# Expert rows that carry their residual and their token number: scatter back in place of gathers

### What does this kernel compute?

```python
x = x + 0.5 * ffn(layernorm(x))
x = x + mla(layernorm(x))          # 16 heads of 8, plus 32 shared rope columns, causal
x = x + 0.5 * ffn(layernorm(x))    # same weights

def ffn(x):
    x = x + attention(rmsnorm(x))  # latent k/v of 64, rope, causal, 16 heads of 8
    return x + moe(rmsnorm(x))

def moe(x):                        # 4 experts, 128 -> 512 -> 128
    top = argmax(x @ gate_w.T + gate_b)
    return W2[top] @ relu(W1[top] @ x + b1[top]) + b2[top]
```

### What was edited?

- A sorted row has 257 numbers: the normalised row, the residual half x + 0.5 * y, and the token's number. It is put together in `rowbuf` (two buffers), and scattered in one piece.
- Each expert tile computes 0.5 * result + residual, and GpSimd scatters the finished rows straight to their places in `x1_dram` (e1) or `out` (e2), with two indirect DMAs a tile. Rows past an expert's end get a number beyond the bounds, which is left out.
- Gathers, the add after them, the stores of slots and halves, and the last stage are gone; a2 loads `x1_dram` directly.
- The zero fill at the start is gone. In its place, ahead of each expert stage, eight indirect DMAs write zero rows behind the four experts' ends.
- The expert weights are laid out by SyncE, in slots 6 and 11 of batch 0, in eight DMAs, not by ScalarE ahead of everything.
- GpSimd: one scatter in each of the slots 43, 46, 49, 53 (all four in slot 48 before); the root of the layer norm in a slot of its own; the scaling of the routed rows goes to ScalarE.
- The routing chain stands in earlier slots, and more of its links in one slot.

```diff
-ROUTE_AT, ROOT_AT, CHOOSE_AT, RANK_AT, SCATTER_AT = 28, 32, 40, 44, 48
-N_AT, Y_AT = -52, -49
-LAT_AT, LAT_DONE_AT = -47, -41
+HALF_IN_AT, ROUTE_AT, ROOT_AT, SCALE_AT, CHOOSE_AT, RANK_AT = 20, 28, 32, 34, 38, 41
+SCATTER_AT = 43, 46, 49, 53
+LN_ROOT_AT, N_AT, Y_AT = -54, -52, -49
+LAT_AT, LAT_DONE_AT = -47, -44
-WBUFS, TOKBUFS, TURNED, YBUFS = 4, 3, 3, 2
+WBUFS, TOKBUFS, TURNED, YBUFS = 4, 5, 3, 2
+ROW = 2 * D + 1
...
 SP, expert tiles
-                    if j >= TOKBUFS:
-                        wait_alone(sp, s["tT_ready"], s["base"]("tT_ready") + j - TOKBUFS + 1, spare)
-                    sp.dma_start(tok[j % TOKBUFS], place_of(sorted_dram, rows_of(j))).then_inc(s[f"tok_in{j % TOKBUFS}"], 16)
...
-                    sp.dma_start(place_of(sorted_dram, rows_of(n)), yexp[n % YBUFS]).then_inc(s[f"y_out{n % YBUFS}"], 16)
+            wait_alone(sp, tails_set, (1 if s is e1 else 2) * STORE * E * TB, spare)
...
+                if j >= TOKBUFS:
+                    wait_alone(sp, s["y_ready"], s["base"]("y_ready") + 2 * (j - TOKBUFS + 1), spare)
+                sp.dma_start(tok[j % TOKBUFS][:, :, :], place_of(row)).then_inc(s[f"tok_in{j % TOKBUFS}"], 16)
...
 GpSimd, routing batches
-                            for i in range(NT):
-                                last_one = pool.tensor_scalar(n2[:, i, :], yout[:, i, :], ers[:, 0, i:i + 1], None, ALU.mult)
-                            last_one.then_inc(s["n2_ready"], 1)
-                        if now := due(s, t, par, slot, SCATTER_AT):
...
-                            for i in range(NT):
-                                scatter(slots_out[:, i:i + 1], n2[:, i, :]).then_inc(s["scattered"], 16)
+                        for i in range(NT):
+                            if now := due(s, t, par, slot, SCATTER_AT[i]):
...
+                                pool.indirect_dma_start(sorted_dram, bass.IndirectOffsetOnAxis(slots_out[:, i:i + 1], 0),
+                                                        rowbuf[buf][:, i, :], None).then_inc(s["scattered"], 16)
+                    if now := due(s, t, par, slot, LN_ROOT_AT):
...
+        def pool_experts(pool, s):
+
+            begin(pool, s)
+            pool.memset(nothing, 0.0).then_inc(cleared, 1)
+            pool.wait_ge(cleared, CLEARED + (1 if s is e1 else 2))
+            wait_alone(pool, s["plan_link"], s["base"]("plan_link") + 1, spare)
+            for e in range(E):
+                for i in range(TB):
+                    pool.indirect_dma_start(sorted_dram, bass.IndirectOffsetOnAxis(tail[:, e, i:i + 1], 0), nothing, None)\
+                        .then_inc(tails_set, 16)
+            rows = s["dst"].rearrange("b t d -> (b t) d")
+            for j in range(TILES):
+                wait_alone(pool, s["y_ready"], s["base"]("y_ready") + 2 * (j + 1), spare)
+                for i in range(TB):
+                    pool.indirect_dma_start(rows, bass.IndirectOffsetOnAxis(targets[j % YBUFS][:, i:i + 1], 0),
+                                            yexp[j % YBUFS][:, i, :], None, bounds_check=B * T - 1, oob_is_err=False)\
+                        .then_inc(s[f"y_out{j % YBUFS}"], 16)
...
 ScalarE, routing batches
+                            for i in range(NT):
+                                last = act.activation(rowbuf[buf][:, i, 0:D], yout[:, i, :], ACT.Copy, scale=ers[:, 0, i:i + 1])
+                            last.then_inc(s["n2_ready"], 1)
...
 ScalarE, start
-            for name, at, n in (("w1", W1_AT, HID), ("w2", W2_AT, HK * D), ("b1", B1_AT, HK)):
...
-            for n in range(ZERO_DMAS):
...
-                act.dma_start(rows.rearrange("(p k) d -> p (k d)", p=P), flat[1][:, 0:k * D]).then_inc(zeroed, 16)
...
 VectorE, expert tiles
+                dve.tensor_scalar(beyond[:, :], lanes[:, :], rows_left[:, j:j + 1], float(SKIP), ALU.is_ge, ALU.mult)\
+                    .then_inc(s["tile_link"], 1)
+                dve.wait_ge(s["tile_link"], base("tile_link") + 2 * (j + 1))
+                dve.scalar_tensor_tensor(y, y, 0.5, row[:, :, D:2 * D], ALU.mult, ALU.add).then_inc(s["y_ready"], 1)
+                dve.tensor_tensor(targets[j % YBUFS][:, :], beyond[:, :], row[:, :, 2 * D], ALU.add).then_inc(s["y_ready"], 1)
```

More of the change, by code:

```diff
@@ L294, in macaron_program @@
         yout = sb("yout", [P, NT, D])
-        xres = [sb(f"xres{i}", [P, NT, D]) for i in range(2)]
-        n2, n2T, gathered = sb("n2", [P, NT, D]), headsT, ybuf
+        rowbuf = [sb(f"rowbuf{i}", [P, NT, ROW]) for i in range(2)]
+        n2T = headsT
         est6 = sb("est6", [P, NT, 6])
@@ L309, in macaron_program @@
         slots_out = sb("slots_out", [P, NT], I32)
[L310 to L319, removed]
+        ends = sb("ends", [P, E], I32)
+        tail = sb("tail", [P, E, TB], I32)
+        lane = sb("lane", [P, TB])
+        lanes = sb("lanes", [P, TB])
+        tiles = sb("tiles", [P, 4, E])
+        tile_no = sb("tile_no", [P, TILES])
+        plan_f = sb("plan_f", [P, 3, TILES])
+        plan = sb("plan", [P, 2, TILES], I32)
+        beyond = sb("beyond", [P, TB])
+        targets = [sb(f"targets{i}", [P, TB], I32) for i in range(YBUFS)]
         flat = [p[:, :, :].rearrange("p c n -> p (c n)") for p in probs]
@@ L407, in begin @@
                 return
-            wait_alone(eng, before["stored"], STORE * (before["first"] + B), spare)
             if before["ffn"]:
-                wait_alone(eng, before["rank_link"], RANK_LINKS * (before["first"] + B), spare)
+                wait_alone(eng, before["scattered"], STORE * NT * (before["first"] + B), spare)
+            else:
+                wait_alone(eng, before["stored"], STORE * (before["first"] + B), spare)
         def begin_ahead(eng, s):
@@ L508, in load_stacks, with make_wexp @@
                         sp.dma_start(to, rows).then_inc(stack_in, 16)
+            def make_wexp(experts):
+                for name, at, n in (("w1", W1_AT, HID), ("w2", W2_AT, HK * D), ("b1", B1_AT, HK)):
+                    first_at = W128[name][0]
+                    picked = w128_in[:, first_at:first_at + E * n].rearrange("p (e c) -> e p c", e=E)
+                    sp.dma_start(wexp_dram[experts.start:E:2, :, at:at + n], picked[experts.start:E:2]).then_inc(wexp_made, 16)
+                b2 = b2_in.rearrange("e (o d) -> e o d", o=1)[experts.start:E:2].broadcast_to([len(experts), P, D])
+                sp.dma_start(wexp_dram[experts.start:E:2, :, B2_AT:WROW], b2).then_inc(wexp_made, 16)
             def step(t, par, slots=range(SLOTS)):
@@ L512, in step @@
                 for slot in slots:
[L513 to L517, removed]
-                                wait_alone(sp, s["y_ready"], b, spare)
[L519 to L535, removed]
+                    if now := due(s, t, par, slot, X_AT):
+                        b, _ = now
+                        if some(b):
+                            wait_alone(sp, s["n_ready"], b, spare)
+                            if s["ffn"]:
+                                wait_alone(sp, s["y_ready"], b, spare)
+                        sp.dma_start(xin[:, :, :], tokens(s["src"], b - s["first"])).then_inc(s["x_in"], 16)
                     if isinstance(t, int) and t - s["first"] in (-3, -2) and slot == (Y_AT + 2) % SLOTS:
@@ L573, in step @@
[L573 to L580, removed]
+                        if now := due(s, t, par, slot, HALF_IN_AT):
+                            b, buf = now
+                            if some(b - 1) if isinstance(b, int) else True:
+                                wait_alone(sp, s["scattered"], STORE * NT * (b - 1), spare)
+                            sp.dma_start(rowbuf[buf][:, :, D:2 * D], tokens(s["src"], b - s["first"])).then_inc(s["half_in"], 16)
@@ L582, in sp_attention @@
+                    if not s["ffn"]:
+                        if now := due(s, t, par, slot, 28):
+                            b, _ = now
+                            wait_alone(sp, s["o_taken"], b + 1, spare)
+                            sp.dma_start(tokens(s["dst"], b - s["first"]), yout[:, :, :]).then_inc(s["stored"], 16)
+                    if s is a1 and isinstance(t, int) and t == 0 and slot in (6, 11):
+                        make_wexp(range(E)[slot == 11::2])
             return step
@@ L584, in sp_experts, with place_of @@
         def sp_experts(sp, s):
[L586 to L592, removed]
+            def place_of(row):
+                return sorted_dram[bass.ds(row * ROWS, ROWS), :].rearrange("(p i) d -> p i d", i=TB)
             begin(sp, s)
-            wait_alone(sp, s["before"]["scattered"], STORE * NT * (s["before"]["first"] + B), spare)
@@ L674, in _ @@
             sp_experts(sp, e2)
-            sp_last(sp)
+            tiles_stored(sp, e2)
         def pool_attention(pool, s):
-            def gather(to, slots):
-                return pool.indirect_dma_start(to, None, sorted_dram, bass.IndirectOffsetOnAxis(slots, 0))
-            def scatter(slots, rows):
```

(31 more changed lines are left out.)

252 lines of the change are left out of this document (92 added, 160 removed).

### What does the profiler show before the change?

The page is one execution under the profiler, slowest core; times in us unless marked ns, Lnnn a source line. Parts: engine busy times, 40 slices in busy tenths (PEclk is TensorE's granted clock), DMA queues, the critical chain, the costliest instruction groups (busy, mean ns, idle before and its releaser), DMA issues.

```text
span 3127.6 us, 65972 instructions
## 1 busy us (share of the span) xinstructions
PE 2456.5 (79%) x18268; PEld 1344.2 (43%) x18332; DVE 1797.8 (57%) x8200; ACT 1583.8 (51%) x2255; POOL 1656.8 (53%) x2171
## 2 busy tenths in 40 slices
PE   1488888888967747999999999678888888895760
PEld 0144444444437722454444445334444444444650
DVE  0388777677830016677677767168777777861001
ACT  0176666565633323555555555437656665662330
POOL 2467777777640034555554542547776767741006
PEclk9999999899979967999999999769999999997995
DMA  7533434333314537475656655333334333323545
GB/s 257 143 82 74 89 74 85 73 80 83 69 51 154 166 96 147 104 141 116 135 121 122 136 109 93 78 76 83 88 73 89 77 76 86 74 56 102 167 142 145
DMA packets 294868, 329.58 MB, mean 105 GB/s; under 512 B 36270, under 2 KB 269776, under 8 KB 284368
## 3 DMA queue, kind: packets, MB, share of 16 engines
q1 hardware_dynamic: 282624, 289.52, 41.1%
q0 software_dynamic: 8192, 16.79, 2.0%
q10 hardware_dynamic: 3792, 20.46, 1.6%
HBM read 220.82 MB, written 107.42 MB: 105 GB/s over the span
## 4 chain that ended last, share of the span: by engine, by line
PE 55%; issue 12%; DMA 8%; POOL 7%; DVE 6%; SPq 5%; ACT 4%; DVEq 0%; POOLq 0%; ACTq 0%
PE ps_pv L1226 13%; PE ps_max L1204 12%; PE ps_scores L1184 9%; PE ps_mix L1099 5%; PE ps_mix L1093 4%; PE ps_mix L1089 3%; DVE masked L1492 3%; PE ps_scores L1187 3%; DMA probs<-sorted_dram 3%; PE ps_scores L1274 3%; PE ps_max L1284 2%; DMA qstack<-mT 2%; POOL sorted_dram L683 2%; SPq L508 1%; DMA kstack<-rows_dram 1%
## 5 line engine op out<-in xcount | busy, mean ns | idle before, releaser
L1492 DVE CUSTOM_DVE_ANT_0 masked<-ps_max,con 128x512 bf16<-128x512 f32 (+3 forms) x3072 | 1402.4, 487 | 624.1 <-PE ps_max L1204 558.4
L892 ACT ACTIVATE probs<-ps_scores 128x1024 f32<-128x1024 f32 x960 | 974.9, 1021 | 517.1 <-PE ps_scores L1187 257.9
L1204 PE MATMUL ps_max<-kstack,qstack 96*128 96x256 bf16 (+7 forms) x3072 | 794.3, 315 | 139.4 <-DVE mx L1492 103.4
L699 POOL TENSOR_SCALAR_AFFINE_SELECT probs<-probs 128x512 f32<-128x512 f32 x768 | 484.4, 645 | 489.6 <-ACT probs L892 482.2
L1184 PE MATMUL ps_scores<-qstack,kstack 97*128 97x512 bf16 (+7 forms) x3072 | 674.7, 304 | 37.1 <-ACT probs L892 20.1
L1226 PE MATMUL ps_pv<-probs,vones 128*18 128x512 f32 (+3 forms) x6144 | 552.4, 457 | 56.9 <-POOL probs L699 56.9
L1204 PEld LDWEIGHTS ps_max<-kstack,qstack 96*128 96x128 bf16 (+1 forms) x3072 | 270.7, 100 | 650.9 <-DVE mx L1492 460.0
L1184 PEld LDWEIGHTS ps_scores<-qstack,kstack 97*128 97x128 bf16 (+1 forms) x3072 | 286.0, 100 | 188.4 <-issue 44.8
L1226 PEld LDWEIGHTS ps_pv<-probs,vones 128*18 128x18 f32 x6144 | 127.1, 99 | 304.9 <-issue 219.2
L1492 DVE DVE_READ_ACCUMULATOR2_ANT mx<- 128x1 f32 x3072 | 253.2, 82 | 0.0
L1187 PE MATMUL ps_scores<-qrope,krope 128*128 128x384 bf16 (+3 forms) x960 | 246.6, 294 | 0.0
(11 more groups left out here) (135 smaller groups left out, 3000.3 us busy)
## 6 DMA issues: line engine op xcount, KB each, us to landing
probs<-wexp_dram SPq DMA_DIRECT2D x70, 578.0 KB, 3.9
kstack<-k_dram SPq DMA_DIRECT2D x576, 64.0 KB
q_dram<-qparts SPq DMA_DIRECT2D x48, 384.0 KB, 2.5
k_dram<-kparts SPq DMA_DIRECT2D x48, 384.0 KB, 2.5
qstack<-q_dram SPq DMA_DIRECT2D x96, 192.0 KB
sorted_dram<-probs ACTq DMA_DIRECT2D x8, 2048.0 KB, 23.9
qstack<-r_dram SPq DMA_DIRECT2D x64, 256.0 KB
kstack<-r_dram SPq DMA_DIRECT2D x64, 256.0 KB
```

The costliest lines, as they stand in the source:

```text
L699: last = pool.affine_select(out=v, in_=v, compare_op=ALU.is_ge, fill=0.0, base=0, pattern=[[0, 4], [1, P]], channel_multiplier=-1)
L892: act.activation(probs[quad % 2][:, piece, :], ps_scores[c % 2][:, :], ACT.Exp, scale=s["scale"])\
L1204: last = pe.matmul(ps[:, k * width:(k + 1) * width], qstack[par][0:s["krows"], h + k, i * P:(i + 1) * P], kstack[par][0:s["krows"], h + k, ...
L1492: last = dve.tensor_tensor_reduce(masked[n % 2][:, k * width:(k + 1) * width], ps_max[n % 2][:, k * width:(k + 1) * width], const("mask")[ ...
```

### How long did it take before?

| What | Value |
|---|---|
| median of the runs | 3137.64 us |
| profiled execution, its own time | 3129.46 us |
| its span | 3127.6 us |
| mean granted TensorE clock | 0.917 |
| TensorE busy | 2456.5 us (79%) |
| VectorE busy | 1797.8 us (57%) |
| ScalarE busy | 1583.8 us (51%) |
| GpSimd busy | 1656.8 us (53%) |
| HBM traffic | 105 GB/s over the span |

### Faster or slower?

The edit cost 2.8% of the run time.

The kernel after the change takes 3219.18 us (median of 4 runs, 3206.98 to 3254.76), the kernel before 3136.64 us in the same comparison. The ratio is 1.0275, with a 95% interval of 1.0214 to 1.0336: slower, by about 83 us, where 2910 us was forecast.

What follows compares the result with a forecast made beforehand. Steady FFN batches were read as TensorE, 79% busy, held up by GpSimd. Terms -105, -82, -30, -15, -5, +14, 0 and -5 (drains) gave 3137.6 - 228 = about 2910 us, range 2835 to 2990.

Steps and rivals of the forecast that it cites:

- The routing batches: About 30 steady FFN batches of 49.5 us: spreading GpSimd's scatters and moving the scaling to ScalarE gains 3.5 us each, -105.
- other waits will take part of this back: In the steady FFN batches, ScalarE's 4 extra instructions and semaphore latencies reduce the gain, so 3.5 us a batch is counted.
- The forecast gain of a batch: Per steady FFN batch, 3.6 us of TensorE idle and some 3 us of slow matmuls, counted as 3.5 us gained.
- The expert tiles: Expert stages, a tile pair every 10.15 us: SyncE losing the store (about -1 us) balances VectorE's extra steps and doubled row: 0.
- The slow outcome that was named as a risk: Two-buffer output scatters pace the tiles, 8 us against 5.1, +203 over 70, batches gain nothing: about 3235 us; slower, chance 0.02.
- The start: ScalarE's first activation moves from 55.22 to near 17 us as weight issues (35 us) go to SyncE: -30 net.
- a mask row may come late: In batch 0, behind the 35 us of weight issues moved to SyncE; included in the -30 net at the start.
- The end: The 87 us from first gather to span end fall away; two scatters and their landing take about 5: -82.
- The zero rows: Eight tail scatters stand before the first tile of each expert stage: +14.
- The MLA phase: MLA batches lose the add of the gathered rows, -15; the turn from experts to MLA has no gathers, -5.

Runs made afterwards that it cites:

- e1: Not a run: the expert stage whose finished rows go to `x1_dram`; its tiles took 190.4 us before the change and 221.3 after.
- e2: Not a run: the expert stage whose finished rows go to `out`; its tiles, to the last instruction, took 189.1 us before the change and 240.0 after.

### Why was the prediction wrong?

The forecast was 2910 us, 228 us less; measured were 3219.18 us, 83 us more.

- **The routing batches: forecast -105 us, measured +119 us in the profiled executions. This is the main cause of the outcome.** The step read was: GpSimd's burst of four scatters, norm and scaling holds up the causal selects, TensorE stands 3.6 us and then runs slowly; spread out, this goes, and a batch gains 3.5 us. The selects did come in time: TensorE's wait for them in a1 went from 27.4 us to 0.9. (It had been 2.61 us in the batch that was read, not 3.6; for about another microsecond TensorE was at other products.) But a scatter now stood directly ahead of GpSimd's 5.5 us of rope products and selects, which have no gap in either kernel, and VectorE's small tensor_scalar after the statistics, begun as that scatter ended, waited all through them: 2159 ns on average in place of 413, over 5 us in 15 of 48. The maxima behind it came late, and TensorE's wait for them went from 30.9 to 89.3 us in a1. With the five small VectorE instructions behind the statistics made tensor_reduce, the line fell to 152 ns and the kernel took 3122.16 us, about 95 us less, though GpSimd, which there subtracts the mean, was busy for 142 us more. With nearly the old lump of scatters instead (three in slot 49, one in 53), and so none directly ahead of that stretch, it took 3079.38 us, 4.8 points (about 149 us, from the ratios) less. The step that failed is "other waits will take part of this back", which was thought of for ScalarE and the semaphores: the trace of the kernel before already had this line, at 413 ns and up to 1.29 us beside GpSimd, and it wasn't asked what a spread of GpSimd's work does to VectorE.
- **The forecast gain of a batch exists, but not through the spread.** With the scatters in slots 49, 49, 49 and 53, nearly as lumped as before, the batches that don't hold a turn of the loop take 45.0 us, against about 48.3 for the same batches before: 3.3 us less, where 3.5 were forecast. With the loop written out in both kernels the two phases take 70 us less than before (642.1 each against 675.2 and 679.0), where 105 were forecast. TensorE's wait for the selects stayed at 3.3 us in a1, so the lump of scatters alone had not made it. What remains of the change in them is the root in its own slot, the scaling on ScalarE and the earlier routing chain; which of these brings it wasn't separated.
- **Part of that gain went into the turns of the batch loop.** In the same run four batches of each routing phase took 52 to 54 us: VectorE stands for 5.4 to 6.6 us at a turn, 3.0 to 3.2 before, and the granted clock is 0.56 in the 6 us behind it. With the loop written out as well, all steady batches take 45 us and the kernel 3018.73 us, and the kernel before, written out alone, 3101.20. So the turns take about 55 us of the one and 34 of the other by the ratios, whose intervals overlap, and 73 and 24 us of the routing phases in the profiled executions. The forecast had no term for them. In each of these standstills the DMA trace has one load of 8 KB of instructions; it starts 0.7 to 0.8 us after VectorE has stopped before, and 2.7 to 3.8 us after with the late scatters, and VectorE goes on 2.2 to 2.9 us behind its start in both. So the longer standstill goes with a later load; whether VectorE waits for that load, and why it starts later, stays open.
- **The expert tiles: forecast 0, measured +31 and +51 us.** The forecast saw the token load in the loop of the tiles and balanced the store that SyncE loses against the doubled row. The cost of the wait was put at nothing. In truth a tile's 257 KB of rows land in 3.6 us in place of 2.4 for 128 KB, its buffer is held until the addition at the tile's end and not only until the transpose, and the load stands behind the weights in SyncE's order; TensorE waits about 3 us once in most pairs of tiles (2.9 on average in e1, where it was 1.6 before), and behind the wait its two products take 3.62 and 2.99 us, at a granted clock of 0.50, against 1.89 and 1.95 in the pair's other tile. A mean pair takes 11.7 us in e1 and 12.5 in e2, in place of 10.1. With the token load issued one tile ahead and a sixth buffer, a tile takes 3.8 to 3.9 us (5.0 before, 5.9 and 6.3 after) and the kernel 3096.24 us. The slow outcome that was named as a risk, output scatters setting the pace at 8 us a tile while the batches gain nothing, didn't occur: in that run the same scatters kept up with 3.8 us a tile. Its 3235 us lie near the measured time by luck; its own terms, with the others of the forecast kept, add up to 3218.
- **Each of the three repairs alone brings the kernel below the one before**: by 0.3% with tensor_reduce (0.9952 to 0.9992), by 2.0% with the late scatters, by 1.1% with the early token loads. So neither loss alone would have made the change slower. They weren't run together.
- **The start: forecast -30, measured +8.** ScalarE did start 38 us earlier. The note that "a mask row may come late" was right and was priced too low: SyncE is held 52 us by eight DMA issues, and TensorE waits 40.7 us for the row behind them. With the layout put back on ScalarE, that wait is gone and the first output comes 21 us earlier; the total of that one run, 3212.30 us, can't be told from the kernel after.
- **The end: forecast -82, measured -91.** The mechanism and nearly the size held.
- **The zero rows: forecast +14 for both stages, measured +29.** Eight scatters 1.27 us apart start 4.4 us after the last row scatter, and the first token load waits 4.8 us behind the last one's issue: 18.1 us for each stage in place of 3.6. The count was right; the term left out the wait before the first of them and the landing.
- **The MLA phase: forecast -20 with its start, measured -24.** The parts were off in opposite directions: 5 was forecast for the start, which gave 17, and 15 for the batches, which gave 7.

### What carries over to other kernels?

Before work of GpSimd is spread or moved, look at what VectorE issues in those slots: list VectorE's small groups with each shape apart, and where a 4-number instruction takes 0.4 us on average and over 1 us at times, it is already waiting for GpSimd; keep scatters from directly ahead of a long stretch of GpSimd's work there, or use a form that waited for nothing here, such as tensor_reduce. Whether gaps within the stretch would help was not tried. When a loop over tiles has its load in the cycle, price everything that the buffer is now held for, and issue the load of the next tile ahead of the large load of this one. A saving in the steady batch is to be followed to the turns of the loop and to the clock behind them, where a good part of it can be lost.

### What did the runs show of the hardware?

- A tensor_scalar of VectorE on 128x4 numbers waited 5.4 to 5.6 us through back-to-back instructions of GpSimd, and ended with them, ahead of the scatter that followed after a gap of 0.16 us; its twin takes 0.15 us. In all 15 such cases a scatter had ended at most 0.04 us ahead of the stretch, and each of the 13 instructions that began before the stretch's first product, as that scatter ended, waited through all six. In the kernel with the late scatters, where no scatter stands directly ahead, it got in at the end of the instruction then running (1.22 us at most in the routing phases), though the stretch was 10.6 us long. Of those that began behind a scatter but up to 0.13 us after the first product, some waited long and some did not; what decides there wasn't found. A tensor_reduce over a dimension of one, as a copy, took 149 to 158 ns in the same place, in all 48 cases.
- A tensor_scalar of GpSimd on 128x128 float32 takes 437 ns at the least with an addition and a multiplication, and 782 with a subtraction and a multiplication.
- A turn of the hardware loop holds VectorE for 3.0 to 3.2 us in the routing phases of the kernel before and for 4.8 to 6.6 in those of the kernel after, with nothing in its rows that it waits for. A load of 8 KB of instructions falls into each: VectorE goes on 2.2 to 2.5 us behind its start in the one kernel and 2.5 to 2.8 in the other, and the difference lies in how late it starts (0.7 to 0.8 us after VectorE stops, and 2.1 to 3.9). With late scatters and the loop written out, 2.6 us remain over the whole kernel in seven places.
- A DMA that lays out the expert weights costs the queue that issues it 5 to 9 us: 15.95 us for three and 8.81 for one on SyncE. What stands behind it in that queue waits: a mask row came so late that TensorE stood for 40.68 us.
- The same products of TensorE take 3.62 and 2.99 us behind a wait of 2.90 us for a load, at a granted clock of 0.50 in the first 3.5 us, and 1.89 and 1.95 us in the next tile, which doesn't wait, at 1.00: one late load is paid twice, once as idle time and once as the granted clock at its lower level.
